# One core, a two-layer vision tower: h split at the joint of the last two passes, and the last four token tiles finished in another order and on other engines

**Trace summary.** How to read it: one execution, slowest core, us unless ns; L and a number is a source line. 1 busy time by engine, 2 the same in 40 slices (tenths; PEclk the granted TensorE clock), 3 DMA queues, 4 the chain that set the end, 5 groups by cost and what they waited for, 6 DMA issues and landing times.

```text
span 300.6 us, 7857 instructions
## 1 busy us (share of the span) xinstructions
PE 287.8 (96%) x3374; PEld 241.8 (80%) x3374; DVE 221.5 (74%) x436; ACT 163.6 (54%) x293; POOL 97.5 (32%) x109
## 2 busy tenths in 40 slices
PE   8999999999999999999999999999999999989853
PEld 7888788888898787989888887888989878768841
DVE  0159889999669888960778599999816959968582
ACT  1028775855644466744567435666564657377142
POOL 3010430307335002634132350030733501928523
PEclk9999999999999999999999999999999999979975
DMA  6999500000000000400740000000000000001102
GB/s 187 289 399 409 209 3 2 2 3 0 2 4 0 0 4 1 142 3 2 252 203 0 0 3 1 2 2 2 2 2 2 0 2 2 0 3 37 37 0 71
DMA packets 9282, 17.20 MB, mean 57 GB/s; under 512 B 1440, under 2 KB 6944, under 8 KB 8736
## 3 DMA queue, kind: packets, MB, share of 16 engines
q1 hardware_dynamic: 9248, 16.71, 15.6%
HBM read 15.66 MB, written 1.05 MB: 56 GB/s over the span
## 4 chain that ended last, share of the span: by engine, by line
PE 62%; DVE 22%; ACT 6%; DMA 3%; SPq 3%; issue 3%; DVEq 0%; ACTq 0%
PE banks L532 35%; DVE work L1334 6%; PE banks L600 5%; PE dslot L646 4%; PE dslot L578 4%; PE dslot L634 4%; PE dslot L635 4%; DVE pt L1368 4%; DMA work<-wqkv_dram 3%; SPq L338 3%; PE dslot L670 2%; DVE wqkv L1224 2%; DVE rowmax L1344 1%; PE banks L502 1%; DVE wqkv L1393 1%
## 5 line engine op out<-in xcount | busy, mean ns | idle before, releaser
L532 PE MATMUL banks<-xt,wqkv 128*128 128x512 f32 x384 | 91.5, 394 | 0.0
L532 PEld LDWEIGHTS banks<-xt,wqkv 128*128 128x128 f32 x384 | 71.6, 188 | 16.3 <-ACT work L897 0.2
L532 PE MATMUL banks<-wqkv,xt 128*128 128x512 f32 x192 | 51.1, 403 | 0.0
L1368 DVE STREAM_TRANSPOSE pt<-work 32x512 f32<-32x512 f32 x64 | 45.0, 703 | 1.2
L532 PEld LDWEIGHTS banks<-wqkv,xt 128*128 128x128 f32 x192 | 34.9, 188 | 8.3 <-ACT work L883 0.3
L427 POOL TENSOR_TENSOR ot_lo<-early,ot_hi 128x512 fp32r<-128x512 f32 x16 | 20.7, 1317 | 62.6 <-ACT ot_hi L914 62.6
L427 POOL TENSOR_TENSOR ot_lo<-ot_full,ot_hi 128x512 fp32r<-128x512 f32 x14 | 18.7, 1359 | 58.4 <-ACT ot_hi L914 58.4
L1334 DVE TENSOR_TENSOR work<-dslot,alibi 32x512 f32<-32x512 f32 x32 | 22.0, 687 | 14.1 <-PE dslot L578 13.2
L635 PE MATMUL dslot<-wo_lo,ot_hi 128*128 128x256 f32 x128 | 30.4, 278 | 0.0
L373 POOL TENSOR_TENSOR rstd<-veps,mhalf 128x4 f32<-128x4 f32 (+1 forms) x9 | 9.7, 1081 | 53.8 <-DVE veps L1163 53.8
L1334 DVE TENSOR_TENSOR work<-dslot,keep 32x512 f32<-32x512 f32 x32 | 22.0, 687 | 6.8 <-PE dslot L578 6.0
(11 more groups left out here) (133 smaller groups left out, 515.1 us busy)
## 6 DMA issues: line engine op xcount, KB each, us to landing
work<-wqkv_dram SPq DMA_DIRECT2D x6, 512.0 KB, 10.2
early<-wqkv_dram SPq DMA_DIRECT2D x6, 512.0 KB, 5.7
ot<-w_dram SPq DMA_DIRECT2D x2, 1024.0 KB, 14.6
early<-patches_dram SPq DMA_DIRECT2D x2, 768.0 KB, 8.0
wo<-wo_dram SPq DMA_DIRECT2D x1, 1024.0 KB, 14.7
early<-wo_dram SPq DMA_DIRECT2D x1, 1024.0 KB, 9.2
early<-tok_w_dram SPq DMA_DIRECT2D x6, 128.0 KB, 3.1
early<-patches_dram SPq DMA_DIRECT2D x6, 128.0 KB, 3.0
```

The source lines that it names most:

```text
L532: mm = pe.matmul(out, lhsT(a, k), rhs(b, k), start=((k, a, b) == terms[0]), stop=((k, a, b) == terms[-1]))
L1368: last = dve.transpose(pt[rows, q % 2, :, near], S[rows, q % 2, :, :])
```

**Timings so far.**

| what | value |
|---|---|
| median of three runs | 300.9 us (300.8 to 302.19) |
| profiled execution, its own time | 302.38 us |
| span in the profile | 300.6 us |
| TensorE busy | 287.8 us, 96% |
| VectorE busy | 221.5 us, 74% |
| ScalarE busy | 163.6 us, 54% |
| GpSimd busy | 97.5 us, 32% |
| chain that ended last, by engine | PE 62%, DVE 22%, ACT 6% |
| mean granted TensorE clock | 0.977 of full speed |

**Task.**

```python
h = h + _L1_attn_ref(_layernorm(h), W_qkv, b_qkv, W_out, b_out)
h = h + _L1_ffn_ref(_layernorm(h), rhs)

def _L1_ffn_ref(lhs, rhs):
    lhs_scale = max(max(abs(lhs), axis=2), 1e-12) / 127      # one for each token
    rhs_scale = max(max(abs(rhs), axis=0), 1e-12) / 127
    q_lhs = clip(round(lhs / lhs_scale), -127, 127)
    q_rhs = clip(round(rhs / rhs_scale), -127, 127)
    return (q_lhs @ q_rhs) * lhs_scale * rhs_scale

def _layernorm(x): return (x - mean) / sqrt(var + 1e-5)
```

**Patch.** The last half of h is given its bias in pass 2, rounded by ScalarE at the end of pass 2, and its remainder is made by VectorE right after the first softmax_finish of pass 3. It stood behind the second softmax_finish. The parts of h now lie over other columns of the weights.

At the end, GpSimd takes a standard deviation (a power of 0.5) and no reciprocal one; the guard of 1e-12 is moved into the variance, so that the factor is one reciprocal of max(amax / 127, std), and the scale of the result is worked out behind it. GpSimd rounds and clamps the first pair, VectorE the last pair tile by tile. TensorE runs ten products of ones before the transposes. All four transposes of the last pair's tiles come before its product, VectorE empties the last one, the three engines share the finishing, and each of the last four tiles is stored by itself.

```diff
-            for i in range(0, TILES - 2, 2):
+            for i in range(0, HT, 2):
                 sp.wait_ge(y_ready, i + 2)
                 sp.dma_start(out[:, i:i + 2, :], y[:, i:i + 2, :]).then_inc(y_out, 16)
-            for i in range(TILES - 2, TILES):
-                sp.wait_ge(y_last, i - TILES + 3)
+            for i in range(HT, TILES):
+                ...
                 sp.dma_start(out[:, i, :], y[:, i, :]).then_inc(y_out, 16)
...
+            def quantise_first():
+                x = xn[:, 0:2, :]
+                pool.wait_ge(factor_ready, 2)
+                for i in range(2):
+                    pool.tensor_scalar(xn[:, i, :], xn[:, i, :], factor[:, i:i + 1], MAGIC, ALU.mult, ALU.add)\
+                        .then_inc(rounding, 1)
+                pool.wait_ge(rounding, HT + D_OUT + 2)
+                pool.tensor_scalar(x, x, MAGIC + INT8_MAX, MAGIC - INT8_MAX, ALU.min, ALU.max)\
+                    .then_inc(first_quantised, 1)
...
-            attention(2, 5)
+            attention(2, 6)
             power(6, 0)
             attention(3, 6)
-            power(7, 1, 0, 2)
-            power(8, 1, 2, HT)
-            finish(HT)
+            deviation(7, 0)
+            quantise_first()
+            deviation(8, 2)
+            finish_fourth()
+            finish_sixth()
...
+            def stay_warm():
+                n = D_AT[PASSES - 1, "s", UNITS - 1]
+                pe.wait_ge(slot_emptied[n % D_RING], n // D_RING + 1)
+                for _ in range(WARM_END):
+                    pe.matmul(dslot[n % D_RING][:, 0, 0:P], ones[:, :], ones[:, :], start=True, stop=True)
...
-            for s in range(D_OUT):
-                pe.wait_ge(xq_ready, D_OUT + s + 1)
-                int8_transpose(1, 2 * s)
-                int8_transpose(1, 2 * s + 1)
-                int8_product(1, s)
+            stay_warm()
+            pe.wait_ge(first_quantised, 1)
+            int8_transpose(1, 0)
+            int8_transpose(1, 1)
+            int8_product(1, 0)
+            for i in range(2, HT):
+                pe.wait_ge(last_quantised, i - 1)
+                int8_transpose(1, i)
+            int8_product(1, 1)
...
             centre(7, 1, 0, 2)
             keep_h(0)
             centre(8, 1, 2, HT)
+            empty_int8(1, 0, 2)
             keep_h(1)
-            act.wait_ge(consts, 6)
-            empty_int8(1, 0, 2)
-            empty_product(1, 0)
-            empty_int8(1, 2, 4)
+            act.wait_ge(scales_ready, 1)
+            act.activation(y[:, HT, :], filled(("product", 1, 0))[:, 0:D], ACT.Identity,
+                           scale=tscale[:, HT:HT + 1]).then_inc(act_emptied, 1)
+            empty_int8(1, 2, 3)
...
+            def end_factors(n, first):
+                tiles = slice(first, first + 2)
+                for i in (first, first + 1):
+                    dve.wait_ge(centred, HT + i + 1)
+                    step(dve.tensor_reduce(amax[:, i:i + 1], xn[:, i, :], AX.X, ALU.max, apply_absolute_value=True))
+                settle()
+                dve.wait_ge(std_ready, n)
+                step(dve.scalar_tensor_tensor(out=top[:, tiles], in0=amax[:, tiles], scalar=1.0 / INT8_MAX,
+                                              in1=std[:, tiles], op0=ALU.mult, op1=ALU.max))
+                settle()
+                dve.reciprocal(factor[:, tiles], top[:, tiles]).then_inc(factor_ready, 1)
...
                 softmax_finish(p, 1)
-                if p == PASSES - 1:
-                    dve.wait_ge(h_split, 1)
-                    for k in range(D_OUT):
-                        ins = dve.tensor_tensor(h_parts[LO][k], h_pair(k), h_parts[HI][k].bitcast(F32), ALU.subtract)
-                    ins.then_inc(h_split, 1)
                 softmax_shift(p, 2)
...
-                    quantise_tokens(2, 0, 2)
-                    factors(8, 1, 2, HT)
-                    quantise_tokens(3, 2, HT)
+                    dve.wait_ge(factor_ready, 2)
+                    end_scales(0)
+                    end_factors(2, 2)
+                    quantise_last()
+                    end_scales(2)
...
-            for e in range(2):
-                i = TILES - 2 + e
-                step(dve.scalar_tensor_tensor(out=y[:, i, :], in0=abank[n % A_RING][:, e * D:(e + 1) * D], ...))
-            settle()
-            dve.wait_ge(h_kept, HT)
-            for i in range(TILES - 2, TILES):
-                dve.tensor_tensor(y[:, i, :], y[:, i, :], h[:, i, :], ALU.add).then_inc(y_last, 1)
+            turned_last()
+            dve.wait_ge(act_emptied, A["product", 1, 0] + 1)
+            step(scaled(0, 1))
+            add_h(HT + 1)
+            dve.wait_ge(scales_ready, 2)
+            dve.wait_ge(act_full, A["product", 1, 1] + 1)
+            scaled(1, 0).then_inc(last_scaled, 1)
+            step(scaled(1, 1))
+            add_h(HT + 3)
```

More of the change, by code:

```diff
@@ L61 @@
 WARM = 6
+WARM_END = 10
+LEAST = 1e-12 / INT8_MAX
 MAGIC = 1.5 * 2.0 ** 23
@@ L228, in build @@
         factor = sb("factor", [P, HT])
+        std = sb("std", [P, HT])
+        half_power = sb("half_power", [P, HT])
         banks = ctx.enter_context(nc.psum_tensor("banks", [P, A_RING, 512], F32))
@@ L265, in build @@
         rounding = sem("rounding")
+        std_ready = sem("std_ready")
+        scales_ready = sem("scales_ready")
+        first_quantised = sem("first_quantised")
+        last_quantised = sem("last_quantised")
+        last_columns = sem("last_columns")
+        last_scaled = sem("last_scaled")
         y_rows = sem("y_rows")
@@ L316, in build @@
             loaded[name] = sem("ld_" + name)
-        h_parts = [[wqkv[:, part, k, 0:2 * D] for k in range(D_OUT)] for part in (HI, LO)]
+        h_parts = [[wqkv[:, part, :, k * HDIM:k * HDIM + D] for k in range(D_OUT)] for part in (HI, LO)]
         def h_pair(k):
-            return h[:, HT + 2 * k:HT + 2 * k + 2, :].rearrange("p i d -> p (i d)")
+            return h[:, HT + 2 * k:HT + 2 * k + 2, :]
         def out_of(slot, i):
@@ L340, in _ @@
             out = t["out"].rearrange("(t p) d -> p t d", p=P)
-            for i in range(0, TILES - 2, 2):
+            for i in range(0, HT, 2):
                 sp.wait_ge(y_ready, i + 2)
                 sp.dma_start(out[:, i:i + 2, :], y[:, i:i + 2, :]).then_inc(y_out, 16)
-            for i in range(TILES - 2, TILES):
-                sp.wait_ge(y_last, i - TILES + 3)
+            for i in range(HT, TILES):
+                if i % 2 == 0:
+                    sp.wait_ge(y_ready, HT + (i - HT) // 2 + 1)
+                else:
+                    sp.wait_ge(y_last, (i - HT) // 2 + 1)
                 sp.dma_start(out[:, i, :], y[:, i, :]).then_inc(y_out, 16)
-            sp.wait_ge(y_out, 16 * (TILES // 2 + 1))
+            sp.wait_ge(y_out, 16 * (HT // 2 + HT))
         @block.gpsimd
@@ L356, in _ @@
             pool.wait_ge(pool_step, 2)
+            pool.memset(half_power[:, :], 0.5).then_inc(pool_step, 1)
             pool.tensor_copy(identb[:, :], ident[:, :]).then_inc(consts, 1)
@@ L367, in _, with power @@
             pool.wait_ge(consts, 6)
-            def power(k, half, first=0, last=HT):
-                tiles = slice(first, last)
+            def power(k, half):
                 pool.wait_ge(var_ready, k + 1)
-                pool.tensor_tensor(rstd[:, half * HT + first:half * HT + last], veps[:, tiles],
-                                   mhalf[:, tiles], ALU.pow)\
+                pool.tensor_tensor(rstd[:, half * HT:(half + 1) * HT], veps[:, :], mhalf[:, :], ALU.pow)\
                     .then_inc(rstd_ready, 1)
@@ L413, in finish, with deviation, finish_fourth, finish_sixth @@
                     pool.wait_ge(y_columns, i + e + 1)
-                    if i >= HT:
-                        pool.wait_ge(h_kept, i - HT + e + 1)
                     pool.tensor_tensor(y[:, i + e, :], y[:, i + e, :], h[:, i + e, :], ALU.add).then_inc(y_ready, 1)
+            def deviation(k, first):
+                tiles = slice(first, first + 2)
+                pool.wait_ge(var_ready, k + 1)
+                pool.tensor_tensor(std[:, tiles], veps[:, tiles], half_power[:, tiles], ALU.pow).then_inc(std_ready, 1)
+            def quantise_first():
[7 more added lines that the diff above has]
+                    .then_inc(first_quantised, 1)
+            def finish_fourth():
+                pool.wait_ge(act_emptied, A["product", 1, 0] + 1)
+                pool.tensor_tensor(y[:, HT, :], y[:, HT, :], rsb[:, :], ALU.mult).then_inc(y_columns, 1)
+                pool.wait_ge(y_columns, HT + 1)
+                pool.wait_ge(h_kept, 1)
+                pool.tensor_tensor(y[:, HT, :], y[:, HT, :], h[:, HT, :], ALU.add).then_inc(y_ready, 1)
+            def finish_sixth():
+                pool.wait_ge(last_scaled, 1)
+                pool.wait_ge(h_kept, 3)
+                pool.tensor_tensor(y[:, HT + 2, :], y[:, HT + 2, :], h[:, HT + 2, :], ALU.add).then_inc(y_ready, 1)
             def attention(p, normalised):
```

(108 more changed lines are left out.)

1 line of the change is left out of this document (removed).

**After the run.** The edit saved 1.6% of the run time.

The changed kernel took 297.55 us (median of four runs, 297.24 to 298.13) against 301.54 us for the kernel before beside it. The ratio is 0.9842, with a 95% interval of 0.9812 to 0.9872, so 4.8 us less (3.9 to 5.7); the two medians, of four executions each, lie 4.0 us apart. The profiled execution took 298.13 us with a span of 295.7 us.

The account below looks back on a forecast made before the run. VectorE's chain of waits in the middle of the last pass and the tail after the last output product carry the end; 300.9 - 2.2 - 2.7 = 296.0 us, expected range 294.2 to 298.2 us.

Parts of the forecast that it names:

- the last pass: Last pass, where VectorE's list is the chain of waits: about 2.2 us less in all, up to unit 3's softmax.
- the tail: After the last output product: about 2.7 us less, the last scaling going from 296.6 to about 294.1 us.
- The remainder of h moved into a wait: VectorE, last pass: of 3.54 us, 1.6 come back, the attend going from 266.5 to about 264.9 us.
- Whether it fits: Remainder of h in VectorE's 3.07 us wait for scores: it fits but for 0.5 us at most.
- The clock: TensorE, last pass: with less idling the attend takes nearer 1.2 us than 1.99; 0.6 us counted.
- The first transposes: TensorE, tail: the first pair's transposes, at 290.9 us before, come 0.5 us earlier.
- The ten products of ones: TensorE, tail, before the transposes: they take 2.4 us and end about 290.3 us.
- The last pair's rounding: VectorE, tail: can start near 291.1 us, not 292.3, where it waited for the first pair's rounding.
- the last scaling: Tail: goes from 296.6 to about 294.1 us with single tiles, shared emptying and perhaps the full clock.
- the addition shared by two engines: End of the tail: the addition after the last scaling splits over two engines; no separate size given.
- The rival: GpSimd's rounding slows 1.5 times, attend and last factors stay as late: 301.2 us; within 0.5% had chance 0.06.

Follow-up runs that it names:

- the joint alone: Kernel before with bias early, h rounded at the end of pass 2, its remainder behind pass 3's first softmax_finish, and the old tail: 299.50 us, ratio 0.9928.

**Why the prediction was right.**

The main cause of the 4.8 us is that work left VectorE's list at two places where the other engines wait for it, and that TensorE kept its full clock behind both. Between the two traces, whose spans differ by 4.9 us, the last pass gave 2.92 us between the softmax shifts of its second and last units and 0.22 behind them, and the tail, from the first of the last statistics to the end, 2.31 us. 0.55 us were lost at the start, where the load of the weights ended later and the change does nothing. Of the 2.92 us, 1.61 are the order of the work and 1.31 the clock.

The forecast was 2.2 us for the last pass and 2.7 for the tail. That its sum of 4.9 us agrees so well is in part luck: the last pass gave 0.9 us more, the tail 0.4 less, and the start took 0.55. The forecast time of 296.0 us also started from a median of 300.9 us of three executions, where the kernel before has medians of 301.54 and 301.63 beside the later ones; the changed kernel took 297.55 us, inside the range of 294.2 to 298.2 but 1.5 us above its middle.

**The remainder of h moved into a wait: right, and of the size forecast.** The prediction said that the 3.54 us would not come back whole, because TensorE's next attend also needs GpSimd's quantised first half, and gave 1.6 us. With the remainder alone put back to its old place, the stretch from unit 1's to unit 3's shift grew by 1.61 us (24.96 against 23.35) at the same clock. In the changed kernel the last transposes ahead of the attend still wait for GpSimd, whose last two writes end at 264.94 us, 0.06 us before they start. But GpSimd isn't alone in limiting the gain, as the prediction had it: TensorE waits only 0.18 us for it and 0.17 us once before, where it had waited 1.13, 0.29 and 0.17 us before the change. So TensorE's own list ahead of the attend was nearly full as well. By these rows, as an estimate, the attend could have come at most some 0.35 us earlier with GpSimd done in time.

**Whether it fits: better than forecast.** The prediction left up to 0.5 us that might not fit into the wait of 3.07 us. The remainder took 1.29 us, with 1.74 us of wait left behind it. At the old place it took 3.54 us in all three traces that have it there, each time while GpSimd subtracted two tiles in SBUF for 3.02 us; at the new one GpSimd is idle. The Trainium skill, page "SBUF — State Buffer", section "Who interferes with whom", says that a VectorE instruction with two SBUF inputs contends with a GpSimd one that reads SBUF. The trace agrees: 1.77 us for one subtraction against 0.65.

**The clock: the right mechanism with a term mis-sized.** The prediction counted 0.6 us for an attend at full clock. In the trace of before it was 1.31 us (26.27 - 24.96), because the scores behind the attend ran at half clock too (1.66 us against 1.14). With the remainder put back the attend started as late after unit 1's shift as before (22.80 and 22.81 us), so the 1.31 us is not the earlier bias and rounding. But the drop isn't in every execution: the kernel with the remainder put back waited as long, kept its clock in the profiled execution, and had a lower mean clock in five of ten. Of 17 executions of the kernel before, five at a mean clock of 0.987 to 0.988 had a median of 300.65 us and five others at 0.977 to 0.978 one of 302.63 us; the execution traced before the change, at 0.977 and 302.38 us, is one of the slow kind, so the 1.31 us is probably more than the change brings on average. The mean clock of an execution also counts a drop in the tail, so it doesn't tell the two apart. The Trainium skill, page "TensorE: Matmul & The Clock Gate", section "What's actually happening", says of the clock's rise that it is "run-variable", the same kernel giving different counts of slow matmuls. That executions of one kernel differ is also what is seen here, for the fall.

**The tail: right in direction, 0.4 us too large.** The forecast was 2.7 us, and the traces give 2.31. The first transposes start 0.85 us earlier (4.87 against 5.72 us after the first of the last statistics; 0.5 forecast). The ten products of ones took 2.39 us, for which 2.4 was forecast. The start of the first transposes matters little: without those products they start 0.2 us earlier still, the last pair's rounding doesn't move, and the tail was 13.00 us against 13.12. The last pair's rounding starts 1.16 us earlier (5.97 against 7.13 us after the statistics; 1.2 forecast), and it stands before the last transposes, product and scaling. The step that fell short is the last scaling, forecast 2.5 us earlier and measured 2.21 (9.24 against 11.45 us after the statistics). Its operand, the last product, ended at about 291.3 us, but tile 5's addition stood before it on VectorE and took 0.93 us beside an addition by GpSimd. And the addition shared by two engines gave only 0.1 us: from that scaling to the end it is 3.88 us where it was 3.98.

**The parts of the tail.** With VectorE rounding the first pair the tail was 0.35 us longer, with the old factors 0.56 us. If the two simply add up, 1.4 us (2.31 - 0.91) remain for the finishing order and the clock, which no run parts: the last four transposes and the last product took 0.66 and 0.60 us at full clock, 1.07 and 1.01 at half, 0.82 us together. With the first part of the change alone, in an execution whose clock fell only after the first transposes and product of the tail, the old tail took 15.14 us and not 15.43, with the last pair's rounding at the same 7.13 us after the statistics in both. So of the 2.31 us at least 0.3 is the clock. Whether the ten products of ones hold it isn't settled: without them it held in the profiled execution, through a wait of 1.86 us, but two of four executions had a mean clock of 0.988 and 0.989, lower than any of the changed kernel's four (0.994 to 1.0).

**The rival: not seen.** It held that GpSimd's rounding of the first half would take 1.5 times as long and keep the attend where it was, and that its rounding of the first pair and the power behind it would hold the last factors to the old time. Its last two writes of the first half took 3.39 us where they took 2.96 before, 1.15 times, with VectorE's transposes beside them, and the attend came 1.62 us earlier. The last factors were ready in time for a rounding 1.16 us earlier.

The two parts don't add up exactly in the times: the joint alone took 2.2 us off (1.4 to 2.9), the kernel with the remainder put back, which has the new tail, 1.8 us (0.9 to 2.7), both 4.8 us (3.9 to 5.7). The intervals allow plain addition, and the stretches in the traces add up. How often an execution of the kernel before loses the clock in the last pass stays open, since the mean clock of an execution doesn't tell where it fell.

**What to carry to other kernels.**

Work that waits for nothing belongs where its engine waits anyway: 3.54 us left the list between the shifts. For VectorE work with two inputs in SBUF it should also be a place where GpSimd is idle. Here one subtraction cost 1.77 us beside GpSimd's and 0.65 without it. What such a move brings is set by the next wait and by the waits that are left on the engine that follows, which can be read beforehand: of the 3.54 us 1.61 came back, since GpSimd's result was due then and TensorE had waited only 1.59 us before its attend. Where an operation with a loose deadline stands before one that ends the kernel on the same engine, as tile 5's addition before the last scaling, it takes back a part of what was gained upstream.

**What was not expected of the hardware.**

The granted clock fell to half after waits of 1.13 and 0.29 us in one execution and stayed full after waits of 1.12 and 0.29 us in another, of nearly the same instructions. With five products of ones in the longer wait all six executions kept a mean clock of 0.995 or more, though their times show no clear gain. At the end the clock held through a wait of 1.86 us without any filling in the execution that was profiled.

A VectorE step on a 128x2 tile took 0.60 us beside GpSimd's clamping and 0.17 us without it. An addition of 128x256 took 0.93 us when GpSimd's addition started 0.07 us before it, and 0.42 us when that had started 0.58 us before.

VectorE's subtraction of the row maximum in the last unit ran beside GpSimd's multiplications in every trace and had no fixed length: 0.69 us when these had started 0.65 us before it, 1.08 us when 0.90 us before (in the kernel before the change), and 1.22 us when 0.06 us before (with the five filling products).
